# Two blocks' first scores inside the projection stage of a windowed-attention kernel, and the two halves of the value product exchanged

## The chip, the cores and the metric

The kernel runs on one core of a Trainium2 chip. The metric is the device time of one execution in microseconds (us), the median of the runs. The core has five engines that run side by side and are ordered by semaphores alone: TensorE (PE, matrix products into PSUM), VectorE (DVE), ScalarE (ACT), GpSimd (POOL) and SyncE (SP), which here issues every DMA.

## The reference

The input x has 4 sequences of 2048 tokens, 256 wide. Two residual blocks follow each other:

```python
# x: (4, 2048, 256); 16 heads of 16; one shared key head and value head
h = layernorm(x)
q, k, v = h @ Wq.T, h @ Wk.T, h @ Wv.T            # q: 16 heads, k and v: one head of 16
logits = einsum('btnh,bsh->bnts', q, k) / 4
probs  = softmax(where(abs(t - s) <= 64, logits, -1e30))
x = x + einsum('bnts,bsh->btnh', probs, v).reshape(b, t, 256) @ Wf.T + bf
h = layernorm(x)
x = x + h @ W.T + b + h @ (up_aux @ (lora_up @ (lora_down @ down_aux))).T
```

## The kernel before

**Stage 1** (`p1`) runs over 16 tiles of 512 tokens. DVE computes the statistics of tile s + 2 (L722, L727) and normalises it (L749), with a power on POOL in between (L835). PE transposes tile s + 1 (L442) and projects tile s: keys and values together (L432), then queries in two halves (L419). ACT copies each projection out of PSUM, and DVE, ACT and POOL split it into three bf16 parts by subtraction (L735, L637, L844), so that later bf16 products keep fp32's precision. SP stores the parts (L292, L296) and the values (L301) to scratch tensors in HBM and loads x four tiles ahead (L265).

**Stage 2** (`p2`) runs over 64 blocks of 128 tokens, as a software pipeline: in step n, PE computes the scores of block n (`scores`, L489, six batches j of up to three 16-token groups), whose maxima DVE reduces (L780); transposes the maxima's three parts of block n - 1 (L572), which POOL has split (L871 to L877), ACT copies (L677) and SP writes by DMA into three extra rows of the query operand (L360); computes block n - 2's scores again, transposed and with mask and maximum folded in (`scores_t`, L508 and L514), of which ACT takes the exponential (L656, L659); multiplies block n - 3's probabilities by the values (`times_v` L528, `times_rest` L536), with the output projection (L595) and the residual addition on DVE (L806); and finishes block n - 4 (transposition L563, ffn product L578).

**Operands.** A tile of four blocks gets its queries by six DMAs (`q_load`, L318) into `qin` and its keys by seven (`k_load`, L330, L332) into `kt`. A block's queries are copied on ACT into `qs` (L695), block 0's on DVE (L820); its keys are copied on POOL by `keys` into `kg` and `ke` (L857, L859). A block's values come by one DMA (L348) into `vm`; POOL spreads the last group of them into `vbd` (L897).

**PSUM.** `sbank` holds the scores (two banks, shared with stage 1's transpositions), `tbank` the transposed scores, `pvbank` two banks: both halves a of the value product, with the output projection `wfbank` in the upper part of half 0. Stage 1 uses `pvbank` only in its first tiles, for the small weight products.

**Order.** Each engine runs its own program in order; a wait stands in its queue, and what is behind it waits too. `p1_loop` runs tiles up to 13, `between` writes the hand-over out: tile 14, `hand_over(-1)` (keys and queries of block 0), tile 15, block 0's scores (`p2(0, 0)`), the last value transposition (`p1(TILES, 0)`), block 1's (`p2(1, 1)`). Then `p2_loop` runs from block 2, in a loop of eight blocks. SP has an order of its own: `first_tiles` issues the key loads of tile 0 after tile 7's stores, six query loads of tile 0 in twos after tiles 8 to 10, those of tile 1 after tiles 11 to 13, and the keys of tile 1 after tile 14. `stores(n)` writes block n - 2's maxima, `loads(n)` loads operands.

The waits of `times_v`, in their order: the value load, `s_ot` (the half's last reading), `s_x2` (L806 of the block before, which reads `wfbank` in half 0), `s_ex` (two pairs of exponentials), the last two or three again for half 1.

Of the kernel before, what the change touches and what calls it, by code (L numbers as in the profile page):

```python
# [85 lines left out]
def build(nc, x, wq_t, wkv_t, wf_t, bf_rows, wffn_t, b_rows, down_t, up_t, down_aux, up_aux_t,  # L86
# [6 lines left out]
    with ctx:  # L93
# [133 lines left out]
        def p1_loop(engine, step, setup):  # L227
# [8 lines left out]
            for s in range(TILES - SLOTS, TILES - 2):  # L236
                step(s, s % SLOTS)

        def between(p1, p2, hand_over=lambda n: None):

            p1(TILES - 2, SLOTS - 2)
            hand_over(-1)
            p1(TILES - 1, SLOTS - 1)
            hand_over(0)
            p2(0, 0)
            hand_over(1)
            p1(TILES, 0)
            p2(1, 1)
            hand_over(2)
# [10 lines left out]


        @block.sync
        def _(sp):
# [108 lines left out]
            def first_tiles(s):  # L372

                if s == 7:
# [35 lines left out]
        def _(pe):  # L410
            pe.wait_ge(s_early, 16 * EARLY)

            def p1(s, u):
# [13 lines left out]
                if there(pj, TILES):  # L427
# [7 lines left out]
                    mm.then_inc(s_kv, 1)  # L435
                q(0)
                if there(tr, TILES):
# [536 lines left out]
```

## Time and profile before

| | |
|---|---|
| median of 3 runs | 562.21 us (560.27 to 563.56) |
| profiled execution, its own time | 562.26 us |
| its span, first to last instruction | 560.4 us |
| PE busy | 518.9 us (93%) |
| DVE, POOL, ACT busy | 423.8, 380.0, 360.7 us |
| mean granted TensorE clock | 0.97 |
| DMA | 81.11 MB, mean 145 GB/s |

The span goes from the first instruction to the last; the time of the execution has about 1.9 us more around it. A busy share tells how long an engine had work under way, not how fast the work went. The clock is the share of full TensorE speed (2.4 GHz) that the chip granted. A timeline row gives start, duration, engine, line, operation and operands; an idle time in brackets is that of the engine ahead of the row, with what ended it.

### The profile page before, as it was taken

To read this page: it belongs to the slowest core of one execution; us is meant where nothing else is said; L and a number is where in the kernel's file an instruction comes from. 1 tells how busy PE (TensorE), PEld (TensorE's weight loads), DVE (VectorE), ACT (ScalarE), POOL (GpSimd) and SP (SyncE) were. 2 spreads that over 40 slices of the span, in tenths; PEclk is the share of its full clock that TensorE was granted. 3 is DMA by queue.
4 is the path that set the end of the run, shared out by engine and by line. 5 is a ranking of instruction groups with operands and counts; after the bars stand their busy time and mean duration, and the time that the engine had idled before them with its cause. 6 is when DMAs were issued, how large, how long until landed. Compare 5 with 4: busy or idle time off the path is not lost.

```text
span 560.4 us, 16862 instructions
## 1 busy us (share of the span) xinstructions
PE 518.9 (93%) x4700; PEld 348.1 (62%) x4700; DVE 423.8 (76%) x1116; ACT 360.7 (64%) x786; POOL 380.0 (68%) x852
## 2 busy tenths in 40 slices
PE   2999978859999999999999999999999999999995
PEld 2455534435766666777677666666776666677762
DVE  6888857646878877888787877787887788788842
ACT  1666746625776766677677667676777767667752
POOL 1567746744776777777777667777777767777753
PEclk9999979958999999999999999999999999999997
DMA  7599789854656575655556566565755657562211
GB/s 229 173 254 296 227 269 313 267 150 79 136 108 131 127 154 119 125 128 115 132 113 134 114 137 133 118 145 119 140 125 120 145 118 155 115 133 63 61 32 39
DMA packets 144899, 81.11 MB, mean 145 GB/s; under 512 B 101818, under 2 KB 130272, under 8 KB 144864
## 3 DMA queue, kind: packets, MB, share of 16 engines
q1 hardware_dynamic: 144864, 80.69, 60.1%
q8 instruction: 17, 0.28, 0.2%
q14 instruction: 18, 0.15, 0.1%
HBM read 56.12 MB, written 23.76 MB: 143 GB/s over the span
## 4 chain that ended last, share of the span: by engine, by line
PE 79%; issue 7%; POOL 4%; DVE 3%; DMA 3%; SPq 2%; ACT 1%; POOLq 0%; DVEq 0%
PE pvbank L528 12%; PE bank L489 12%; PE qbank L578 11%; PE pvbank L595 11%; PE bank L508 10%; PE pvbank L536 7%; PE qbank L419 3%; PE bank L514 3%; PE qbank L563 3%; PE qbank L585 3%; DMA xt<-in_x 2%; POOL qp L844 2%; POOL rs L835 1%; PE qbank L572 1%; PE bank L442 1%
## 5 line engine op out<-in xcount | busy, mean ns | idle before, releaser
L780 DVE TENSOR_REDUCE mx<-bank 128x3 f32<-128x432 f32 (+1 forms) x384 | 201.0, 552 | 17.8 <-PE bank L489 10.1
L656 ACT ACTIVATE pm<-bank 128x512 f32<-128x512 f32 x256 | 145.8, 600 | 16.3 <-PE bank L508 10.5
L489 PE MATMUL bank<-kg,qs 113*128 113x144 bf16 x1024 | 119.7, 230 | 4.0 <-DVE mx L780 3.5
L489 PEld LDWEIGHTS bank<-kg,qs 113*128 113x128 bf16 x1024 | 82.7, 99 | 39.6 <-issue 22.5
L787 DVE STREAM_TRANSPOSE ot<-pvbank 128x512 f32<-128x512 f32 x64 | 45.9, 717 | 51.9 <-PE pvbank L536 51.9
L508 PE MATMUL bank<-qs,kg 116*128 116x256 bf16 x512 | 78.1, 274 | 5.1 <-DMA qs<-mt 5.0
L528 PE MATMUL pvbank<-pm,vm 128*32 128x256 f32 x1024 | 69.4, 387 | 9.7 <-DVE x L806 2.5
L871 POOL TENSOR_TENSOR mp<-mx,zero 128x16 bf16<-128x16 f32 x64 | 14.2, 222 | 93.0 <-DVE mx L780 93.0
L578 PE MATMUL qbank<-wcen,x2T 128*128 128x256 f32 x256 | 71.5, 402 | 1.0 <-ACT x2T L672 0.9
L595 PE MATMUL pvbank<-wf,onT 128*128 128x256 f32 x256 | 69.0, 392 | 0.5 <-ACT onT L682 0.5
L672 ACT COPY x2T<-qbank 128x256 f32<-128x256 f32 x64 | 23.8, 373 | 70.3 <-PE qbank L563 70.3
L695 ACT COPY qs<-qin 96x1024 f32<-96x1024 f32 x63 | 65.1, 1034 | 0.0
L419 PE MATMUL qbank<-xnT,wq 128*128 128x512 f32 x128 | 64.7, 631 | 0.0
L904 POOL TENSOR_TENSOR ob<-yl,x2b 128x256 f32<-128x256 f32 x64 | 46.6, 728 | 14.4 <-ACT yl L688 10.3
L528 PEld LDWEIGHTS pvbank<-pm,vm 128*32 128x32 f32 x1024 | 31.8, 110 | 34.1 <-issue 26.3
L508 PEld LDWEIGHTS bank<-qs,kg 116*128 116x128 bf16 x512 | 45.4, 98 | 9.6 <-DMA qs<-mt 5.3
L659 ACT ACTIVATE pr<-bank 128x256 f32<-128x256 f32 x64 | 24.6, 385 | 38.8 <-PE bank L514 38.8
L889 POOL TENSOR_TENSOR xr<-xr,bf_bc 128x256 f32<-128x256 f32 x64 | 46.7, 729 | 3.3 <-DMA xr<-in_x 3.3
L578 PEld LDWEIGHTS qbank<-wcen,x2T 128*128 128x128 f32 x256 | 43.8, 190 | 7.2 <-ACT x2T L672 1.7
L881 POOL TENSOR_TENSOR x2b<-x,b_bc 128x256 f32<-128x256 f32 x64 | 46.6, 729 | 1.8 <-DVE x L806 1.6
L806 DVE TENSOR_TENSOR x<-pvbank,xr 128x256 f32<-128x256 f32 x64 | 27.2, 425 | 26.5 <-PE pvbank L595 26.5
L595 PEld LDWEIGHTS pvbank<-wf,onT 128*128 128x128 f32 x256 | 43.5, 190 | 4.6 <-ACT onT L682 1.3
(76 smaller groups left out, 845.7 us busy)
## 6 DMA issues: line engine op xcount, KB each, us to landing
qin<-q_scratch SPq DMA_DIRECT2D x96, 256.0 KB, 4.1
q_scratch<-qp SPq DMA_DIRECT2D x16, 768.0 KB
vm<-v_scratch SPq DMA_DIRECT2D x64, 144.0 KB, 3.2
xt<-in_x SPq DMA_DIRECT2D x16, 512.0 KB, 5.2
xr<-in_x SPq DMA_DIRECT2D x32, 256.0 KB, 4.1
out_y<-ob SPq DMA_DIRECT2D x32, 256.0 KB, 2.4
kt<-k_scratch SPq DMA_DIRECT2D x96, 24.0 KB
k_scratch<-kp SPq DMA_DIRECT2D x16, 96.0 KB
```

The costliest lines, as they stand in the source:

```text
L419: mm = pe.matmul(qbank[:, h], wq[:, c, h * P:(h + 1) * P], xnT[:, par, c], start=(c == 0), stop=(c == FC - 1))
L489: mm = pe.matmul(tile[:, (i - first) * GWIN:(i - first + 1) * GWIN], qs[0:KMASK, u % RING, g, 8 * hp:8 * hp + 8].rearrange("k h q -> k (h ...
L508: mm = pe.matmul(tile[:, i * 256:(i + 1) * 256], kg[0:KALL, sl, 2 * j + i, 0:P // 2].bitcast(BF16), queries(2 * j + i), start=(i == 0), st ...
L528: pe.matmul(pvbank[k * VW:(k + 1) * VW, a, 0:256], vm[:, u % RING, g], pm[:, u % 2, g], start=True, stop=False, skip_group_check=True)
L578: mm = pe.matmul(dbank[:, 0:WIDTH], x2T[:, k], wcen[:, k], start=(k == 0), stop=(k == FC - 1))
L595: mm = pe.matmul(wfbank, onT[:, k], wf[:, k], start=(k == 0), stop=(k == FC - 1))
L656: act.activation(pm[:, par, 2 * j:2 * j + 2].rearrange("p g c -> p (g c)"), tile[:, :], ACT.Exp, scale=SCALE).then_inc(s_ex, 1)
L695: act.copy(qs[0:KROWS, ua % RING], q_rows(ua % BPT, ua // BPT % 2)).then_inc(s_qs, 1)
L780: dve.tensor_reduce(mx[:, u % 2, first:past], sbank[j % 2][:, 0:(past - first) * GWIN].rearrange("p (k c) -> p k c", c=GWIN), AX.X, ALU.ma ...
L881: pool.tensor_tensor(x2b[:], x2[:, u % 2], b_bc[:], ALU.add).then_inc(s_x2b, 1)
L889: pool.tensor_tensor(xr[:, uc % XRING], xr[:, uc % XRING], bf_bc[:], ALU.add).then_inc(s_xb, 1)
L904: pool.tensor_tensor(ob[:, u % 4], yl[:, u % 2], x2b[:], ALU.add).then_inc(s_ob, 1)
```

## The change

Block 0's six batches of scores are issued on PE inside tile 14, two at a time, ahead of the first query half, ahead of the transpositions and ahead of the second half; DVE reduces their maxima there and POOL splits them ahead of tile 14's last query parts. Inside tile 15 follow block 1's first two batches and the transposition of block 0's maxima; block 1's other four batches come after it. All these scores lie in `pvbank`, and so do block 0's transposed maxima. The queries of blocks 0, 1 and 2 are copied on ACT ahead of tiles 13, 14 and 15, and the keys on POOL at the same places. On SP, tile 0's key loads come in two parts after tiles 4 and 5 and its query loads singly after tiles 6 to 11; tile 1's keys come in two parts after tiles 12 and 13, and its query loads only in `loads(0)` to `loads(2)`. The store of block 0's maxima and `loads(0)`, `loads(1)` stand ahead of tile 15's stores. `times_v` goes over half 1 first and waits first for `vbd` and all four pairs of exponentials. Ten waits per block that others imply are dropped or merged on PE.

```diff
+        def score_bank(n, j):
+
+            return pvbank[:, j % 2] if isinstance(n, int) and n < 2 else sbank[j % 2]
+
+        def maxima_bank(m):
+            return pvbank[:, 0] if isinstance(m, int) and m < 1 else trbank
...
-            def k_load(t, par):
+            def k_load(t, par, first=0, past=Q_DMAS):
 
                 if there(t, TILES):
                     at = key_block(t * BPT)
-
-                    wait(sp, s_kc, BPT * (t - 1) + 1)
-                    for copy, part in enumerate(K_PART):
+                    if first == 0:
+
+                        wait(sp, s_kc, BPT * (t - 1) + 1)
+                    for copy in range(first, past):
                         sp.dma_start(kt[copy:KROWS:Q_DMAS, par].bitcast(BF16).rearrange("d (j t) -> d j t", t=P),
-                                     k_scr[0:HD, bass.ds(at, TJ + 2), part]).then_inc(s_k, 16)
-                    sp.dma_start(kt[KROWS:KEDGE, par].bitcast(BF16), edge_row[:, bass.ds(at * P, KT)]
-                                 ).then_inc(s_k, 16)
+                                     k_scr[0:HD, bass.ds(at, TJ + 2), K_PART[copy]]).then_inc(s_k, 16)
+                    if past == Q_DMAS:
+                        sp.dma_start(kt[KROWS:KEDGE, par].bitcast(BF16), edge_row[:, bass.ds(at * P, KT)]
+                                     ).then_inc(s_k, 16)
 
             def loads(n, u):
                 vb, xb_ = n - 1, n
                 t, par = n // BPT + 1, (u // BPT + 1) % 2
-                later = not isinstance(n, int) or n >= BPT
-                if u % BPT < 3 and later:
+                if u % BPT < 3:
                     q_load(t, par, 2 * (u % BPT), 2 * (u % BPT) + 2)
-                if u % BPT == 1 and later:
+                if u % BPT == 1 and (not isinstance(n, int) or n >= BPT):
...
-                if s == 7:
+                if s == 4:
                     sp.wait_ge(s_halo, 16 * 4)
                     for i in range(3):
                         sp.wait_ge(s_stq[i], 16 * S_DMAS)
-                    k_load(0, 0)
-                elif 8 <= s < 11:
-                    q_load(0, 0, 2 * (s - 8), 2 * (s - 7))
-                elif 11 <= s < 14:
-                    q_load(1, 1, 2 * (s - 11), 2 * (s - 10))
-                elif s == 14:
-                    k_load(1, 1)
-
-            for s in range(-2, TILES):
+                    k_load(0, 0, 0, 3)
+                elif s == 5:
+                    k_load(0, 0, 3, 6)
+                elif 6 <= s < 12:
+                    q_load(0, 0, s - 6, s - 5)
+                elif s == 12:
+                    k_load(1, 1, 0, 3)
+                elif s == 13:
+                    k_load(1, 1, 3, 6)
+
+            for s in range(-2, TILES - 1):
...
+            sp.wait_ge(s_mask, 16 * len(masks))
+            stores(2, 2)
             loads(0, 0)
             loads(1, 1)
+            p1(TILES - 1, SLOTS - 1)
             p1(TILES, 0)
-            sp.wait_ge(s_mask, 16 * len(masks))
-            step(2, 2)
-            step(3, 3)
+            stores(3, 3)
+            loads(2, 2)
+            loads(3, 3)
...
             def times_v(n, u):
-                wait(pe, s_v[u % RING], 16 * (n // RING + 1))
-                for a in range(2):
-                    wait(pe, s_ot, n)
+
+                wait(pe, s_vbd, n + 1)
+                wait(pe, s_ex, STU * n + PAIRS)
+                for a in (1, 0):
                     if a == 0:
 
                         wait(pe, s_x2, n)
-                    wait(pe, s_ex, STU * n + 2 * (a + 1))
                     for k in range(HG):
                         g = HG * a + k
                         pe.matmul(pvbank[k * VW:(k + 1) * VW, a, 0:256], vm[:, u % RING, g], pm[:, u % 2, g],
@@ -530,7 +522,6 @@
 
             def times_rest(n, u):
                 wait(pe, s_ex, STU * (n + 1))
-                wait(pe, s_vbd, n + 1)
                 for a in range(2):
                     rows = slice(64 * a, 64 * a + 64)
                     pe.matmul(pvbank[:, a, 0:256], vbd[rows, u % 2].rearrange("p g c -> p (g c)"), pr[rows, u % 2],
@@ -557,8 +548,9 @@
...
                 s(0)
                 if there(e, BLOCKS):
-                    wait(pe, s_x2, e + 1)
-                    wait(pe, s_onT, e + 1)
+
+                    if not there(b, BLOCKS):
+                        wait(pe, s_x2, e + 1)
...
                     wait(pe, s_mp, m + 1)
                     wait(pe, s_x2T, m - 2)
-                    wait(pe, s_mt, m)
                     pe.transpose(trbank[:, 0:P // 2].bitcast(BF16), mp[:].rearrange("p a c -> p (a c)"),
                                  idb[:]).then_inc(s_mtp, 1)
                 if there(e, BLOCKS):
-                    wait(pe, s_x2T, e + 1)
+                    if not there(m, BLOCKS):
+                        wait(pe, s_x2T, e + 1)
                     wait(pe, s_yl, e)
                     for k in range(FC):
                         mm = pe.matmul(dbank[:, 0:WIDTH], x2T[:, k], wcen[:, k], start=(k == 0), stop=(k == FC - 1))
...
                     wait(pe, s_on, b + 1)
                     wait(pe, s_mt, seen(b + 3))
-                    wait(pe, s_x2T, b)
                     for k in range(FC):
                         mm = pe.transpose(trbank[:, k * P:(k + 1) * P], on[:, k], idf[:])
                     mm.then_inc(s_ntp, 1)
@@ -590,7 +581,6 @@
                 s(3)
                 if there(b, BLOCKS):
                     wait(pe, s_onT, b + 1)
-                    wait(pe, s_x2, b)
                     for k in range(FC):
                         mm = pe.matmul(wfbank, onT[:, k], wf[:, k], start=(k == 0),
...
+            def beside_14(k):
+
+                if k == 0:
+                    pe.wait_ge(s_mask, 16 * len(masks))
+                    pe.wait_ge(s_weff, 2)
+                    pe.wait_ge(s_qs, 1)
+                    pe.wait_ge(s_kc, 1)
+                scores(0, 0, 2 * k)
+                scores(0, 0, 2 * k + 1)
+
+            def beside_15(k):
+
+                if k == 0:
+                    pe.wait_ge(s_qs, 2)
+                    pe.wait_ge(s_kc, 2)
+                    scores(1, 1, 0)
+                    scores(1, 1, 1)
+                elif k == 1:
+                    pe.wait_ge(s_mp, 1)
+                    pe.wait_ge(s_mx, NB + 1)
+                    pe.transpose(maxima_bank(0)[:, 0:P // 2].bitcast(BF16), mp[:].rearrange("p a c -> p (a c)"),
+                                 idb[:]).then_inc(s_mtp, 1)
+
+            p1(TILES - 3, SLOTS - 3)
+            p1(TILES - 2, SLOTS - 2, beside_14)
+            p1(TILES - 1, SLOTS - 1, beside_15)
+            p1(TILES, 0)
+            pe.wait_ge(s_mt, 1)
+            for j in range(2, NB):
+                scores(1, 1, j)
+            pe.wait_ge(s_qr, FC * TILES)
+            pe.wait_ge(s_vn, TILES)
...
+            def queries(a, sl):
+                wait(act, s_qin, 16 * Q_DMAS * (a // BPT + 1))
+                wait(act, s_stp, STU * (a - 3))
+                act.copy(qs[0:KROWS, sl % RING], q_rows(sl % BPT, sl // BPT % 2)).then_inc(s_qs, 1)
...
+            queries(0, 0)
+            p1(TILES - 3, SLOTS - 3)
+            queries(1, 1)
+            p1(TILES - 2, SLOTS - 2)
+            queries(2, 2)
+
+            def beside_15():
+                act.wait_ge(s_mtp, 1)
+                maxima(0, 0)
+
+            p1(TILES - 1, SLOTS - 1, beside_15)
...
+            def beside_14(k):
+                for j in (range(0, 2) if k == 0 else range(2, NB)):
+                    maxima(0, 0, j)
+
+            def beside_15(k):
+                if k == 0:
+                    maxima(1, 1, 0)
+                    maxima(1, 1, 1)
+
+            p1(TILES - 3, SLOTS - 3)
+            p1(TILES - 2, SLOTS - 2, beside_14)
+            p1(TILES - 1, SLOTS - 1, beside_15)
+            p1(TILES, 0)
+            for j in range(2, NB):
+                maxima(1, 1, j)
...
+            pool.wait_ge(s_mask, 16 * len(masks))
+            pool.wait_ge(s_k, 16 * K_DMAS)
+            keys(0, 0)
+            p1(TILES - 3, SLOTS - 3)
+            keys(1, 1)
+            p1(TILES - 2, SLOTS - 2, lambda: maxima(0, 0))
+            keys(2, 2)
+            p1(TILES - 1, SLOTS - 1)
```

## Rows read from the trace of the kernel before

**Rows 1.** The page: engine table and its costliest groups (busy, mean ns; idle before).

```profile
PE 518.9 (93%) x4700; PEld 348.1 (62%) x4700; DVE 423.8 (76%) x1116; ACT 360.7 (64%) x786; POOL 380.0 (68%) x852
...
L780 DVE TENSOR_REDUCE mx<-bank 128x3 f32<-128x432 f32 (+1 forms) x384 | 201.0, 552 | 17.8 <-PE bank L489 10.1
```

**Rows 2.** Timeline of a steady block: start us, us, engine, line, count, idle before.

```profile
308.18 0.42 DVE L806 TENSOR_TENSOR x<-pvbank,xr 128x256 f32<-128x256 f32 x1 [0.31 <-PE pvbank L595]
...
308.32 0.40 PE L514 MATMUL bank<-qs,ke 116*32 116x256 bf16 x8
...
308.85 1.07 PE L528 MATMUL pvbank<-pm,vm 128*32 128x256 f32 x16
```

**Rows 3.** Timeline of a block behind a loop boundary.

```profile
221.76 0.42 DVE L806 TENSOR_TENSOR x<-pvbank,xr 128x256 f32<-128x256 f32 x1 [0.46 <-PE pvbank L595]
...
222.44 0.85 PE L528 MATMUL pvbank<-pm,vm 128*32 128x256 f32 x12 [0.29 <-DVE x L806]
```

**Rows 4.** Chain that ended last, steady stretch: start us, us, what.

```profile
308.72 0.13 issue
```

**Rows 5.** List of waits, whole span: total us, times, longest us.

```profile
PE pvbank L528 <- DVE x L806: 2.5, 8, 0.4
```

**Rows 6.** Timeline of stage 1: statistics of x tiles; ACT ends tile 12.

```profile
60.78 1.39 DVE L722 BATCH_NORM_STATS2 st<-xt 128x6 f32<-128x256 f32 x4
...
66.19 1.39 DVE L722 BATCH_NORM_STATS2 st<-xt 128x6 f32<-128x256 f32 x4
...
74.92 1.40 DVE L722 BATCH_NORM_STATS2 st<-xt 128x6 f32<-128x256 f32 x4 [3.33 <-DMA xt<-in_x]
...
94.00 0.62 ACT L637 CAST qp<-qr 128x512 bf16<-128x512 f32 x1 [0.60 <-DVE qr L735]
...
95.38 1.41 DVE L722 BATCH_NORM_STATS2 st<-xt 128x6 f32<-128x256 f32 x4 [1.42 <-DMA xt<-in_x]
```

**Rows 7.** Timeline of the SP queue: key loads, and a store of v.

```profile
65.21 4.90 SPq L330 DMA_DIRECT2D kt<-k_scratch  x6
...
90.86 0.56 SPq L301 DMA_DIRECT2D v_scratch<-vn  x1
```

**Rows 8.** Windows: PE, PEld, DVE, ACT, POOL busy; clock; DMA share; GB/s.

```profile
74.00:76.00 2.00, 0.54 (x2) 0.00 (x0) 1.08 (x4) 0.07 (x1) 0.00 (x0) 1.00 1.04 408
...
78.00:80.00 2.00, 2.00 (x18) 1.15 (x19) 1.84 (x5) 1.30 (x3) 1.02 (x4) 0.50 0.86 171
...
120.00:122.00 2.00, 0.00 (x0) 0.00 (x0) 0.00 (x0) 0.00 (x0) 0.00 (x0) 0.50 0.92 193
```

**Rows 9.** Timeline of the hand-over.

```profile
98.29 0.30 PE L426 MATMUL bank<-idf,kvS 128*128 128x128 f32 x1 [1.46 <-DVE vn L742]
...
104.28 3.70 PE L419 MATMUL qbank<-xnT,wq 128*128 128x512 f32 x8
...
104.89 2.72 POOL L844 TENSOR_TENSOR qp<-qr,qp 128x512 bf16<-128x512 f32 x2 [0.90 <-ACT qp L637]
...
123.36 1.03 PE L508 MATMUL bank<-qs,kg 116*128 116x256 bf16 x4 [5.01 <-DMA qs<-mt]
...
135.54 1.07 PE L528 MATMUL pvbank<-pm,vm 128*32 128x256 f32 x16
```

**Rows 10.** Chain, hand-over: the first DMA of the maxima.

```profile
120.93 2.38 DMA qs<-mt
```

**Rows 11.** Timeline of a steady block: query copy, score weights, diagonal values.

```profile
302.43 1.03 ACT L695 COPY qs<-qin 96x1024 f32<-96x1024 f32 x1
...
303.86 0.18 PEld L489 LDWEIGHTS bank<-kg,qs 113*128 113x128 bf16 x3 [0.33 <-issue]
...
306.02 0.45 POOL L897 TENSOR_TENSOR vbd<-vm,ownmask 128x128 f32<-128x128 f32 x1
```

**Rows 12.** Tile qin: issue ns (min/median/max), and time to landing.

```profile
L318 SPq DMA_DIRECT2D qin<-q_scratch x96: 567/618/1586, 74.5 to 495.0; - x96
...
DMA to landing us min/median/max: 3.4/4.1/8.0
```

More of the change, by code:

```diff
@@ L235, in p1_loop @@
                     step(SLOTS * i + u, u)
-            for s in range(TILES - SLOTS, TILES - 2):
+            for s in range(TILES - SLOTS, TILES - 3):
                 step(s, s % SLOTS)
[L239 to L249, printed above, removed]
+        def score_bank(n, j):
+            return pvbank[:, j % 2] if isinstance(n, int) and n < 2 else sbank[j % 2]
+        def maxima_bank(m):
+            return pvbank[:, 0] if isinstance(m, int) and m < 1 else trbank
         def p2_loop(engine, step, first=2, last=BLOCKS + 5):
@@ L659, in exps, with maxima @@
                     act.activation(pr[:, par], tile[:, 0:256], ACT.Exp, scale=SCALE).then_inc(s_ex, 1)
+            def maxima(m, par):
+                act.copy(mt[:, par], maxima_bank(m)[0:PARTS * UNITS, 0:P // 2].bitcast(BF16)).then_inc(s_mt, 1)
+            def queries(a, sl):
+                wait(act, s_qin, 16 * Q_DMAS * (a // BPT + 1))
+                wait(act, s_stp, STU * (a - 3))
+                act.copy(qs[0:KROWS, sl % RING], q_rows(sl % BPT, sl // BPT % 2)).then_inc(s_qs, 1)
             def p2(n, u):
@@ L676, in p2 @@
                     wait(act, s_m[(u - 3) % RING], 16 * ((m - 2) // RING + 1))
-                    act.copy(mt[:, (u - 1) % 2], trbank[0:PARTS * UNITS, 0:P // 2].bitcast(BF16)).then_inc(s_mt, 1)
+                    maxima(m, (u - 1) % 2)
                 ex(1)
@@ L692, in p2 @@
                 if there(a, BLOCKS):
-                    wait(act, s_qin, 16 * Q_DMAS * (a // BPT + 1))
-                    wait(act, s_stp, STU * (a - 3))
-                    act.copy(qs[0:KROWS, ua % RING], q_rows(ua % BPT, ua // BPT % 2)).then_inc(s_qs, 1)
-            def hand_over(n):
-                if n == 0:
-                    act.wait_ge(s_qs, 1)
-            between(p1, p2, hand_over)
+                    queries(a, ua)
+            queries(0, 0)
[7 more added lines that the diff above has]
+            p1(TILES - 1, SLOTS - 1, beside_15)
             p2_loop(act, p2)
@@ L768, in _, with maxima @@
             p1_loop(dve, p1, setup)
+            def maxima(n, par, j):
+                first, past = BATCHES[j]
+                wait(dve, s_sc, NB * n + j + 1)
+                if j == 0:
+                    wait(dve, s_mp, n - 1)
+                dve.tensor_reduce(mx[:, par, first:past],
+                                  score_bank(n, j)[:, 0:(past - first) * GWIN].rearrange("p (k c) -> p k c", c=GWIN),
+                                  AX.X, ALU.max).then_inc(s_mx, 1)
             def p2(n, u):
@@ L775, in mx_ @@
                     if there(n, BLOCKS):
-                        first, past = BATCHES[j]
-                        wait(dve, s_sc, NB * n + j + 1)
-                        if j == 0:
-                            wait(dve, s_mp, n - 1)
-                        dve.tensor_reduce(mx[:, u % 2, first:past],
-                                          sbank[j % 2][:, 0:(past - first) * GWIN].rearrange("p (k c) -> p k c", c=GWIN),
-                                          AX.X, ALU.max).then_inc(s_mx, 1)
+                        maxima(n, u % 2, j)
                 if there(b, BLOCKS):
@@ L861, in keys, with maxima @@
                     kt[0:KEDGE, sl // BPT % 2, past:past + P // 2].rearrange("k (j o q) -> k j o q", o=2, q=GQ // 2)).then_inc(s_kc, 1)
+            def maxima(m, par):
+                m_ = mx[:, par]
+                wait(pool, s_mx, NB * (m + 1))
+                wait(pool, s_mtp, m)
+                pool.tensor_tensor(mp[:, 0], m_, zero16[:], ALU.add).then_inc(s_mp1, 1)
+                wait(pool, s_mp1, m + 1)
+                pool.tensor_tensor(mr[:, 0], m_, mp[:, 0], ALU.subtract).then_inc(s_mr1, 1)
+                wait(pool, s_mr1, m + 1)
+                pool.tensor_tensor(mp[:, 1], mr[:, 0], zero16[:], ALU.add).then_inc(s_mp2, 1)
+                wait(pool, s_mp2, m + 1)
+                pool.tensor_tensor(mp[:, 2], mr[:, 0], mp[:, 1], ALU.subtract).then_inc(s_mp, 1)
             def p2(n, u):
```

49 lines of the change are left out of this document (13 added, 36 removed).

## The prediction, made before the changed kernel was run

> **What bounds the kernel now.** I read the page's engine table first: PE is busy 93% of the span [rows 1], so the questions are where PE still stands idle and what each stage waits for. The kernel has three stretches. Stage 1 (16 tiles) lasts to about 108 us, the hand-over to about 135 us, and then some 60 blocks pass at one period.
>
> In the steady stretch the timeline of one block [rows 2] and that of a block behind a loop boundary [rows 3] must be read start against start, since matmul ends are modelled. The batch L514 starts at 308.32, the first value matmul L528 at 308.85. The residual addition L806, whose wait stands ahead of the first L528, ends at 308.18 + 0.42 = 308.60: L528 comes 0.25 us behind it. Behind a loop boundary L806 ends 222.18 and L528 starts 222.44, again 0.26 behind, although there L806 is 0.15 us later against L514 (L514 starts 221.75). L528 follows L806, not L514. The chain of waits writes the same gap as 0.13 us of "issue" in a normal block [rows 4], and the list of waits shows L806 as releaser in 8 more cases, 2.5 us together [rows 5]. All else in the steady chain is PE behind PE. From block 1's values to those of rows 2 are 26 blocks in 308.85 - 135.54 us [rows 2, 9]: 6.67 each, with three loop boundaries; 6.62 without them.
>
> In stage 1 a tile's statistics start 5.41 us after the last tile's (60.78, 66.19). Tile 12's start at 74.92 and tile 15's at 95.38 [rows 6], where four periods of 5.41 from 66.19 would give 87.8: 7.6 us are lost. The SP queue shows why [rows 7]: six key loads take 4.90 us from 65.21, and tile 12's x load stands behind them. Tile 15's statistics waited for their x load too (1.42 us), beside two query loads a tile. The granted clock was 0.50 (1.2 of 2.4 GHz) in 78 to 80 us, after PE had been busy 0.54 us of 2 in 74 to 76 [rows 8].
>
> In the hand-over tile 14's first PE instruction starts at 98.29. The first transposed scores start at 123.36 after 5.01 us of waiting for the DMA of the maxima, block 1's values at 135.54 [rows 9]. From 98.29 to 135.54 is 37.3 us. That DMA was issued only at 120.93 and landed in 2.38 us [rows 10]: until then SP issued the second tile's key loads and the last tiles' stores, which stand ahead of it in its program. The clock was 0.50 in 120 to 122 [rows 8].
>
> **The change, part by part.** All sums go against the profiled execution, 562.26 us (span 560.4, 1.9 around it), which is 0.05 from the median 562.21.
>
> (a) Value halves exchanged. The first eight L528 now go to half 1, which L806 doesn't read. What they wait for instead are the four pair exponentials, which were waited for before too, and vbd, which POOL writes in the block before (306.02 + 0.45 [rows 11], 2.4 us early). L806's wait moves behind eight matmuls, 1.07 / 2 = 0.53 us, and is met by then (308.60 + 0.25 against 308.72 + 0.53). So 53 blocks gain 0.13 us and the 8 of rows 5 their 2.5: 6.9 + 2.5 = 9.4 us [rows 4, 5]. Lower end 0 (if the gap is an issue cost of another kind). Upper end: the last of L514's eight matmuls starts some 7/8 of 0.40 in, so L528 can't come before 308.67: 0.18 per block, and 0.05 more in each of the 8, 9.5 + 2.9 = 12.4. I take 9.4, by the chain's row. What is late next? The queries' copy on ACT ends 302.43 + 1.03 = 303.46, the scores' weight load starts 303.86 [rows 11]: 0.4 us of slack, and both sides move together with L514.
>
> The Trainium skill's page "Perfetto Trace Analysis" ("Tensor Engine Instruction (MATMUL, LD_WEIGHTS)") says that a matmul's reported end is estimated from its size. By that, 0.13 is a gap to an estimate and the start-to-start reading (0.18) would be the truer; the sum of (a) would be 12.4, the upper end above, and the rows can't decide it.
>
> (b) Implied waits left out. About ten PE waits per block go or merge. Where several waits stand ahead of L572, L578 and L595, the steady chain shows PE behind PE with no gap. So I cost this at nothing, -1 to +1 us.
>
> (c) Key and query loads moved in stage 1. The key loads of tile 0 go in two halves behind tiles 4 and 5 (2.45 us each, half of 4.90 [rows 7], hence no longer in one piece), query loads singly behind tiles 6 to 11, the second tile's queries behind the hand-over. Each half can delay an x load by up to some 2 us, of which the prefetch hides part: I take 1 us for both (0 to 3). For the denser DMA of one query load a tile another 1 us (0 to 2). That leaves tile 15's statistics at 87.8 + 2 = 89.8.
>
> (d) Queries of block 0 copied on ACT ahead of tile 13, where before DVE did it after tile 14. ACT then waits for the last query load. In the old run the v store of that place ends 90.86 + 0.56 = 91.42 [rows 7], the query load would go out there and land after 4.1 us (median; 8.0 at most) [rows 12], at 95.5, and ACT ends tile 12 at 94.62 [rows 6]. With a shorter period (5.41 instead of (95.38 - 74.92) / 3 = 6.8) ACT comes up to 1.4 us sooner; I take 0.7: it waits 1.6 us (5.5 at the worst) and copies 1.03. Slack of tile work hides some of it: 2.2 us net (0.5 to 5). The other two copies and the two key copies on POOL lie where POOL has no more rs to compute; 0.4 us. So tile 14 begins on PE near 98.29 - 7.6 + 2 + 2.2 + 0.4 = 95.3: stage 1 gives 3.0 us (7 to 0).
>
> (e) The hand-over. Tiles 14 and 15 took 9.7 us on PE (98.29 to 107.98 [rows 9]). Block 0's scores add 2.2 us to that, since four of their six batches wait for a reduction of 0.55 [rows 1]; block 1's first two batches and the maxima's transposition about 0.5 (an estimate from those rows). Its other four batches are paced by reductions, 4 x 0.55 = 2.2, and the edges take another 1.0: block 2 begins 15.6 us after tile 14's first instruction. SP then has no key loads in its way. It waits for tile 14's last remainder, which POOL ended at 104.89 + 2.72, +9.3 [rows 9], and now ends near +11.4 behind block 0's scores, issues three stores in about 2.1 us and the maxima at +13.5, landing at +15.9 with the 2.38 of rows 10: 0.3 us late. Block 2 takes 4.2 us to +20.1. Next late is block 0's v load, which SP issues behind four query loads (0.62 to 1.25 us each [rows 12]) and an x load of 0.5, at +17.3 to +19.8. It lands some 3.4 us later, the least of rows 12, and needs vbd's 0.45 on POOL: +21 to +23.7. I take +22: a wait of 1.6, and this is where the new order of waits (vbd first) bites, with values and block 3's scores queued behind. Then 5.3 us (a period of 6.6 less the ffn and one transposition), with 0.8 for block 1's maxima, queued behind the same loads and tile 15's stores, and 0.5 for block 4's queries: block 1's values start at +28.6. At half clock for a part of it, as in 120 to 122 before [rows 8], 2.5 more; I count half, so +29.9 (+27 to +37). Against 37.3 the hand-over gives 7.4 us (10 to 0).
>
> Sum: 562.26 - 9.4 - 3.0 - 7.4 = 542.5 us.
>
> A page speaks against (d) and (e): the Trainium skill's "TensorE: Matmul & The Clock Gate" (Part 1: The HAM clock gate) has the half clock as the default and activity as what releases it. The trace agrees: 0.50 after the idle stretch at 74 to 76 [rows 8]. A wait for the last query load is such a stretch; the last rival below prices it from rows.
>
> **Rivals.** (1) The gap ahead of L528 isn't L806's: only stage 1 and hand-over count, 562.3 - 10.4 = 551.9. Against: L528 keeps 0.25 in both kinds of block. (2) SP stays the brake of the hand-over: v and block 1's maxima come as late as the old queue let them, tile 13 eats stage 1's gain, and the exchange alone is left, with 1 us: 562.3 - 10.4 = 551.9 too, told from (1) by the period. For: 5.01 us of waiting for the same queue before [rows 9]. (3) Slower. The wait of ACT ahead of tile 13 lasts its worst 5.5 us, PE idles, the clock falls to half as at 78 us, and tiles 13 to 15 and blocks 0 to 3 run at half. Stage 1's gain is gone (98.3), the 15.6 grow by the 9.5 us that the query matmuls (4 x 1.9) and the rest take more, block 1 and the values of block 0 take the old 135.54 - 123.36 = 12.2 [rows 9], and waits 3.5 and 2.4: 98.3 + 43.2 = 141.5, 6.0 behind the old 135.5. With the exchange this still ends at 558.9; it becomes slower than before only where the exchange gives under 6 us (with none of it 568).
>
> **How the numbers follow.** The forecast's mechanism in all its parts 0.64 (its own range 536 to 548), rival (1) 0.13, rival (2) 0.12, rival (3) 0.11, of which 0.07 end slower and 0.03 within the bound; of (1) and (2) 0.02 end within it. Changes under 0.5% (2.8 us) can't be told from none. The range of 535 to 556 leaves out rival (3)'s slower half and the ends of the others. Faster 0.88, same 0.05, slower 0.07.
>
> **What would show it.** Steady period 6.62 falling to 6.49 or 6.44, with no L806 ahead of L528; if it stays 6.62, (a) is wrong. Tile 15's statistics near 90 and no dip of the clock near 78; an ACT wait for qin ahead of tile 13 of 1 to 3 us. Block 0's scores between tile 14's matmuls, block 1's values at 122 to 128. A clock of 0.50 in 95 to 125 with a late qin or vm would be rival (3).

## The result, and the profile after

The changed kernel takes 542.74 us (median of 4 runs, 541.47 to 544.90) against 561.57 for the kernel before beside it (4 runs): ratio 0.967, 95% interval 0.962 to 0.971. Run again in a later comparison (e8 below) it took 543.11, ratio 0.966 (0.962 to 0.970). Its profiled execution is 543.51 us with a span of 541.7, 1.8 us around it. The forecast of 542.5 and the result agree, but not term by term: about 17 of the 19 us come from the steady blocks, of which the forecast had put only 9.4, and 0.6 us from stage 1 and the hand-over, of which it had put 10.4. The rest, under 1 us, lies behind the last block's values.

The page of the changed kernel, engine table and granted clock in 40 slices:

```profile
PE 507.2 (94%) x4700; PEld 342.7 (63%) x4700; DVE 422.4 (78%) x1115; ACT 360.9 (67%) x787; POOL 387.1 (71%) x852
...
PEclk9999999785999999999999999999999999999999
```

PE is busy 11.7 us less than in rows 1 in a span 18.7 us shorter. The clock's dip lies in the slices from about 95 to 135 us and is no smaller than the hand-over's dip before; the other dip, near 78 us [rows 8], is gone.

Timeline of a steady block of the changed kernel (L845 is the old L806, L506 the old L514, L520 the old L528), to be laid beside rows 2:

```profile
307.99 0.42 DVE L845 TENSOR_TENSOR x<-pvbank,xr 128x256 f32<-128x256 f32 x1 [0.30 <-PE pvbank L585]
...
308.13 0.40 PE L506 MATMUL bank<-qs,ke 116*32 116x256 bf16 x8
308.25 0.66 PEld L520 LDWEIGHTS pvbank<-pm,vm 128*32 128x32 f32 x16
308.36 0.82 PE L520 MATMUL pvbank<-pm,vm 128*32 128x256 f32 x12
```

The first value matmul starts 0.23 us behind the first L506, where it was 0.53, and 0.05 us ahead of the end of L845, which it used to follow by 0.25. It starts inside L506's modelled 0.40 us. So the gap was 0.30 us, not the 0.13 between modelled ends [rows 4].

The hand-over of the changed kernel in the timeline (L756 statistics of tile 15, L689 ACT's query copy, L426 tile 14's first PE instruction, L500 the old L508), beside rows 6 and 9:

```profile
90.93 1.41 DVE L756 BATCH_NORM_STATS2 st<-xt 128x6 f32<-128x256 f32 x4
...
94.66 1.04 ACT L689 COPY qs<-qin 96x1024 f32<-96x1024 f32 x1 [3.22 <-DMA qin<-q_scratch]
...
97.35 0.44 PE L426 MATMUL bank<-idf,kvS 128*128 128x128 f32 x1 [3.70 <-DVE vn L777]
...
99.43 3.71 PE L419 MATMUL qbank<-xnT,wq 128*128 128x512 f32 x4
...
117.19 0.98 PE L500 MATMUL bank<-qs,kg 116*128 116x256 bf16 x4 [0.82 <-DMA qs<-mt]
...
125.18 1.93 PE L520 MATMUL pvbank<-pm,vm 128*32 128x256 f32 x16 [3.55 <-POOL vbd L950]
...
134.92 1.04 PE L520 MATMUL pvbank<-pm,vm 128*32 128x256 f32 x16
```

Tile 15's statistics come 4.5 us earlier than in rows 6, but tile 14 begins only 0.9 us earlier (97.35 for 98.29): ACT waited 3.22 us for the query load. The four query matmuls at 99.43 then take 3.71 us, twice the 1.9 of four at full clock (3.70 for eight in rows 9). The first transposed scores come 6.2 us earlier than before, and of that 0.6 is left at block 1's values (134.92 for 135.54).

Windows of the changed kernel (us of PE, PEld, DVE, ACT, POOL; granted clock; DMA share; GB/s), and two pieces of its chain that ended last:

```profile
98.00:100.00 2.00, 2.00 (x23) 1.47 (x16) 1.97 (x5) 1.39 (x4) 1.37 (x2) 0.50 0.03 5
...
112.00:114.00 2.00, 1.08 (x9) 0.52 (x7) 0.95 (x4) 1.30 (x3) 1.02 (x4) 1.00 1.06 393
114.00:116.00 2.00, 0.77 (x7) 0.48 (x8) 1.89 (x5) 0.62 (x1) 2.00 (x2) 1.00 0.40 71
116.00:118.00 2.00, 1.18 (x11) 0.78 (x9) 1.12 (x2) 0.22 (x1) 0.94 (x5) 0.82 1.01 251
118.00:120.00 2.00, 1.94 (x14) 1.25 (x13) 0.61 (x1) 1.90 (x5) 0.00 (x0) 0.50 1.05 230
...
126.00:128.00 2.00, 2.00 (x16) 0.70 (x8) 0.00 (x0) 0.00 (x0) 1.43 (x5) 0.50 0.96 261
```

```profile
89.56 5.08 DMA qin<-q_scratch
...
117.82 6.72 DMA vm<-v_scratch
```

The clock fell twice. The first fall follows ACT's wait for the query load, which left PE idle for 3.70 us ahead of 97.35; it was 0.50 in 98 to 100 us, where the DMA engines moved 5 GB/s. The second came before the wait for the v load (3.55 us, from 121.6 us on), not behind it: the clock was 0.82 in 116 to 118 us and 0.50 from 118 us, after a thin stretch in which PE was busy 1.08, 0.77 and 1.18 of each 2 us. There the last four batches of block 1's scores waited for their reductions (1.60 us the longest) and the first transposed scores for the maxima's DMA (0.82 us). With the wait for v in the middle, the clock stayed at 0.50 until 134 us. The v load, 144 KB, took 6.72 us to land; four query loads and an x load had been issued just ahead of it, and without the four it took 4.7 us (e6).

**Where the time went.** The start of block 1's values splits the run; "blocks" is the way from there to block 63's values, 62 blocks.

| kernel | block 1's values | blocks | commonest period | median us, ratio (95%) |
|---|---|---|---|---|
| before | 135.54 | 412.1 | 6.62 | (560.1 to 562.0 beside the others) |
| changed | 134.92 | 394.8 | 6.30 | 542.74, 0.967 (0.962 to 0.971) |
| e1 exchange alone | 134.07 | 397.9 | 6.35 | 546.04, 0.975 (0.973 to 0.977) |
| e2 waits alone | 134.74 | 402.9 | 6.46 | 551.88, 0.985 (0.983 to 0.987) |
| e3 both, old hand-over | 133.62 | 394.9 | 6.30 | 544.17, 0.972 (0.970 to 0.975) |
| e4 changed, old halves | 138.12 | 402.6 | 6.46 | 551.53, 0.982 (0.979 to 0.986) |
| e5 query copies later | 134.83 | 395.1 | 6.30 | 542.82, 0.967 (0.962 to 0.971) |
| e6 query loads earlier | 128.06 | 395.6 | 6.30 | 537.91, 0.960 (0.956 to 0.964) |
| e7 e5 and e6 | 133.94 | 395.2 | 6.30 | 540.22, 0.961 (0.958 to 0.964) |
| e8 changed, again | 134.87 | 394.9 | 6.30 | 543.11, 0.966 (0.962 to 0.970) |
| e9 two waits swapped | 135.20 | 406.8 | 6.51 | 556.72, 0.992 (0.988 to 0.995) |
| e10 e6, qin complete earlier | 126.33 | 394.8 | 6.30 | 535.64, 0.953 (0.950 to 0.956) |
| e11 e10, maxima first | 125.16 | 395.0 | 6.30 | 537.13, 0.957 (0.953 to 0.960) |
| e12 e11, ACT's order | 126.97 | 394.1 | 6.23 | 534.53, 0.951 (0.948 to 0.954) |

### The profile page after: what moved, and what is told of

Its sections match the earlier page's. It is cut to its first block, busy times and chain, and to the rows that moved or that the text cites. A ratio compares the mean times of both kernels' runs of the same rounds, so it can differ in the third digit from the quotient of the medians.

```text
span 541.7 us, 16490 instructions
## 1 busy us (share of the span) xinstructions
PE 507.2 (94%) x4700; PEld 342.7 (63%) x4700; DVE 422.4 (78%) x1115; ACT 360.9 (67%) x787; POOL 387.1 (71%) x852
## 4 chain that ended last, share of the span: by engine, by line
PE 55%; SPq 20%; DMA 10%; issue 7%; POOL 3%; ACT 2%; DVE 2%; POOLq 0%; ACTq 0%; DVEq 0%
SPq L325 9%; PE bank L481 8%; PE bank L500 8%; PE pvbank L585 7%; PE pvbank L520 7%; PE qbank L570 7%; DMA qs<-mt 5%; PE pvbank L527 5%; PE qbank L419 4%; SPq L312 3%; PE bank L506 3%; DMA xt<-in_x 2%; SPq L355 2%; PE qbank L576 2%; PE qbank L555 2%
## 5 line engine op out<-in xcount | busy, mean ns | idle before, releaser
L811 DVE TENSOR_REDUCE mx<-bank 128x3 f32<-128x432 f32 x372 | 194.7, 551 | 17.6 <-PE bank L481 11.3
L678 ACT ACTIVATE pm<-bank 128x512 f32<-128x512 f32 x256 | 145.8, 600 | 21.7 <-PE bank L500 17.2
L481 PE MATMUL bank<-kg,qs 113*128 113x144 bf16 x992 | 114.7, 228 | 0.8 <-DVE mx L811 0.7
L481 PEld LDWEIGHTS bank<-kg,qs 113*128 113x128 bf16 x992 | 80.0, 98 | 36.8 <-issue 20.2
L500 PE MATMUL bank<-qs,kg 116*128 116x256 bf16 x512 | 79.0, 277 | 4.5 <-DMA qs<-mt 4.1
L520 PE MATMUL pvbank<-pm,vm 128*32 128x256 f32 x1024 | 67.6, 383 | 3.6 <-POOL vbd L950 3.6
L570 PE MATMUL qbank<-wcen,x2T 128*128 128x256 f32 x256 | 69.6, 394 | 0.9 <-ACT x2T L702 0.9
L689 ACT COPY qs<-qin 96x1024 f32<-96x1024 f32 x64 | 66.1, 1033 | 3.2 <-DMA qin<-q_scratch 3.2
L500 PEld LDWEIGHTS bank<-qs,kg 116*128 116x128 bf16 x512 | 45.2, 98 | 11.1 <-issue 5.8
L939 POOL TENSOR_TENSOR rs<-ve,neghalf 128x1 f32<-128x1 f32 x64 | 45.7, 715 | 5.5 <-POOL ve L936 1.0
L845 DVE TENSOR_TENSOR x<-pvbank,xr 128x256 f32<-128x256 f32 x64 | 27.2, 425 | 27.3 <-PE pvbank L585 27.3
```

The lines of the kernel that those rows point to most:

```text
L481: mm = pe.matmul(tile[:, (i - first) * GWIN:(i - first + 1) * GWIN], qs[0:KMASK, u % RING, g, 8 * hp:8 * hp + 8].rearrange("k h q -> k (h ...
L500: mm = pe.matmul(tile[:, i * 256:(i + 1) * 256], kg[0:KALL, sl, 2 * j + i, 0:P // 2].bitcast(BF16), queries(2 * j + i), start=(i == 0), st ...
L520: pe.matmul(pvbank[k * VW:(k + 1) * VW, a, 0:256], vm[:, u % RING, g], pm[:, u % 2, g], start=True, stop=False, skip_group_check=True)
L570: mm = pe.matmul(dbank[:, 0:WIDTH], x2T[:, k], wcen[:, k], start=(k == 0), stop=(k == FC - 1))
L678: act.activation(pm[:, par, 2 * j:2 * j + 2].rearrange("p g c -> p (g c)"), tile[:, :], ACT.Exp, scale=SCALE).then_inc(s_ex, 1)
L689: act.copy(qs[0:KROWS, sl % RING], q_rows(sl % BPT, sl // BPT % 2)).then_inc(s_qs, 1)
```

## The experiments

Three sets of four kernels, each set on one chip with the kernel before beside it.

### The steady blocks: e1 to e4 and e9

**e1**, the exchange alone, in the kernel before:

```diff
-                for a in range(2):
+                for a in (1, 0):
                     wait(pe, s_ot, n)
```

> The kernel before with one edit: the value product goes over half 1 first. All waits and the old hand-over stay. Theory A (the exchange alone makes the steady gain): the period of a steady block falls from 6.62 us to 6.30 to 6.35, the time from 561.6 to about 544 (61 blocks x 0.3 = 18). Theory B (the prediction's size: the exchange is worth 0.13 to 0.18 us a block and the dropped waits the rest): period 6.44 to 6.49, time 550 to 553. Theory C (the dropped waits alone make the gain): 6.6, time 561.

Measured: 546.04 us, blocks 14.2 us shorter than before, commonest period 6.35. That is theory A's period, at 14 us and not 18, because more blocks now stand at over the commonest period. Between 140 and 520 us PE waits for the maxima's DMA 8 times, 2.5 us together, where the kernel before has no such wait. Its steady block:

```profile
301.68 0.42 DVE L806 TENSOR_TENSOR x<-pvbank,xr 128x256 f32<-128x256 f32 x1 [0.30 <-PE pvbank L595]
...
301.82 0.40 PE L514 MATMUL bank<-qs,ke 116*32 116x256 bf16 x8
...
302.05 1.04 PE L528 MATMUL pvbank<-pm,vm 128*32 128x256 f32 x16
```

0.23 us from L514 to L528 here too: the whole 0.30 of that gap is the exchange's, with all the old waits in place.

**e2**, the waits alone, in the kernel before (the other implied waits as in the diff ahead of the prediction):

```diff
-                wait(pe, s_v[u % RING], 16 * (n // RING + 1))
-                for a in range(2):
-                    wait(pe, s_ot, n)
+                wait(pe, s_vbd, n + 1)
+                wait(pe, s_ex, STU * n + PAIRS)
+                for a in (0, 1):
                     if a == 0:
                         wait(pe, s_x2, n)
-                    wait(pe, s_ex, STU * n + 2 * (a + 1))
```

> The kernel before with the implied waits left out and the merged ones ahead of the value product (vbd and four pairs of exponentials first), half 0 still first, old hand-over. Theory A: no change, 561 to 562, since the wait for the residual addition stays ahead of the first value matmul; period 6.6. Theory B: 551 to 556, period 6.45 to 6.53. Theory C: 544.

Measured: 551.88 us, period 6.46. Theory A fell in this half: the waits alone are worth 9.2 us of blocks, as theory B has it. So A's number holds for the exchange and B's for the waits, and neither theory for both. The steady block shows where:

```profile
303.78 0.42 DVE L802 TENSOR_TENSOR x<-pvbank,xr 128x256 f32<-128x256 f32 x1 [0.30 <-PE pvbank L591]
...
303.92 0.40 PE L514 MATMUL bank<-qs,ke 116*32 116x256 bf16 x8
...
304.35 1.07 PE L527 MATMUL pvbank<-pm,vm 128*32 128x256 f32 x16
```

The first value matmul follows the residual addition by 304.35 - 304.20 = 0.15 us instead of 0.25. Of the 0.16 us a block, 0.10 is here; the other 0.06 lies between the rest of the matmuls. One place that the rows show is the ffn product, which loses one of its two waits: it starts 0.12 us behind the short transposition ahead of it in the kernel before (304.96 and 305.08) and 0.05 us behind it here (300.66 and 300.71). That wait wasn't tested by itself.

**e3**, both steady edits with the old stage 1 and hand-over.

> The kernel before with both steady edits (exchange and waits), old stage 1 and old hand-over. Theory D (the moved scores and loads gave next to nothing, as the traces' 135.54 against 134.92 us for block 1's values say): 542 to 544, within 0.3% of the changed kernel. Rival E (the hand-over's new order is worth the predicted 7 us or more, and the trace of the changed kernel shows an unlucky execution): 549 or more.

Measured: 544.17 us; blocks 394.9 us, as in the changed kernel. The two gains overlap (14.2 + 9.2 = 23.4 singly, 17.2 together), since most of the waits' gain is at the gap that the exchange closes. Theory D is borne out: 544.17 is 0.3% from 542.74. Rival E's 549 is far off. The two ratios, 0.972 (0.970 to 0.975) and 0.967 (0.962 to 0.971), come from different sets, and their intervals touch; whether all the rest of the change gives up to 3 us, as the ratios read, or nothing, as the traces do, stays open. In the profiled executions e3 reaches block 1's values 1.3 us earlier than the changed kernel.

**e4**, the changed kernel with `for a in (0, 1)` in the value product.

> The changed kernel with the value halves in the old order, 0 first; all else of the change stays. Theory A: the gap ahead of the first value matmul comes back, period 6.6, time 560 to 562 (542.7 + 18). Theory B: period 6.45 to 6.5, time 551 to 554. Theory C: 543 to 545.

Measured: 551.53 us (0.979 to 0.986), period 6.46 as in e2. These are theory B's numbers and not A's. Without the exchange the changed kernel keeps the waits' gain only.

**e9** tests e2's reading by itself: no wait removed, two of them in the other order.

```diff
+                    wait(pe, s_ex, STU * n + 2 * (a + 1))
                     if a == 0:
                         wait(pe, s_x2, n)
-                    wait(pe, s_ex, STU * n + 2 * (a + 1))
```

> The kernel before with two waits of the value product changing places: the exponentials' wait ahead of the residual addition's, so that the one that is met last stands last in PE's queue. No wait is removed. Theory H (a wait that is already met costs PE about 0.1 us when it stands behind the one that stalled the queue; that is the 0.10 of the 0.16 us by which the dropped waits shorten a block): L528 follows L806 by 0.15 us, not 0.25; period 6.52 us; time 560 - 6 = 554 to 555. Rival I (the number of waits in PE's program counts, wherever they stand): no change, 560 to 561, period 6.62.

Measured: 556.72 us, ratio 0.992 (0.988 to 0.995), period 6.51.

```profile
306.12 0.42 DVE L806 TENSOR_TENSOR x<-pvbank,xr 128x256 f32<-128x256 f32 x1 [0.30 <-PE pvbank L595]
...
306.27 0.40 PE L514 MATMUL bank<-qs,ke 116*32 116x256 bf16 x8
...
306.69 1.07 PE L528 MATMUL pvbank<-pm,vm 128*32 128x256 f32 x16
```

306.69 - 306.54 = 0.15 us, as in e2. The exponentials that the moved wait asks for had ended long before: in the kernel before at 305.62 + 0.60 = 306.22, 2.4 us ahead of the end of L806. So theory H holds: a wait that has long been met costs PE 0.1 us when it stands behind the one that stalls the queue, and moving it ahead of that one hides it. Rival I is out.

### Stage 1 and hand-over: e5 to e8 and e10 to e12

**e5**, the changed kernel with the query copies of blocks 0, 1 and 2 one tile later on ACT:

```diff
-            queries(0, 0)
             p1(TILES - 3, SLOTS - 3)
-            queries(1, 1)
+            queries(0, 0)
             p1(TILES - 2, SLOTS - 2)
-            queries(2, 2)
+            queries(1, 1)
...
             p1(TILES - 1, SLOTS - 1, beside_15)
+            queries(2, 2)
             p2_loop(act, p2)
```

> The changed kernel with ACT's copies of blocks 0, 1 and 2's queries one tile later (ahead of tiles 14 and 15 and behind 15). Theory F (the wait of 3.22 us for qin ahead of tile 13 lets PE idle and halves its clock from 97 to 103 us, and both reach the end): no such wait, clock 1.00 in 96 to 104, block 1's values 4 to 7 us earlier than 134.92, time 537 to 540. Rival G (the hand-over's end is set by the v load and the maxima's DMAs behind SP's queue, whatever tile 13 does): those DMAs move up with the tiles too, but their waits grow by part of it; 540.5 to 542.7.

Measured: 542.82 us, no gain, so theory F's numbers failed here. The list of waits, 88 to 138 us, and a window tell why:

```profile
PE pvbank L481 <- ACT qs L689: 5.8, 2, 3.5
```

```profile
96.00:104.00 8.00, 5.30 (x18) 3.08 (x19) 2.18 (x5) 2.79 (x6) 3.10 (x4) 0.59 0.56 157
```

The wait for qin is gone, but a new one of the same size has come: block 0's scores stand in PE's queue ahead of tile 14's query matmuls and want `qs`, which ACT copies only after all of its work on tile 13, at 97.41. PE stood still for 3.5 us and the clock fell all the same. The edit moved the stall from ACT to PE and didn't remove it, so it decides nothing between F and G.

**e6**, the changed kernel with the second tile's query loads in SP's empty stretches behind tiles 12 and 13:

```diff
-                if u % BPT < 3:
+                if u % BPT < 3 and (not isinstance(n, int) or n >= BPT):
...
                 elif s == 12:
                     k_load(1, 1, 0, 3)
+                    q_load(1, 1, 0, 2)
                 elif s == 13:
                     k_load(1, 1, 3, 6)
+                    q_load(1, 1, 2, 6)
```

> The changed kernel with the second tile's six query loads issued behind tiles 12 and 13, where SP and the DMA engines stood idle, and not behind the first maxima. Theory G: the v load of block 0 goes out 2.5 us earlier and lands in 3.4 us, not 6.7, so the wait ahead of its vbd (PE idle 3.55 us) is gone, block 1's maxima come 2 to 4 us earlier, the clock stays up: 536 to 539. Rival F (tile 13's wait counts, this doesn't): 541 to 543.

Measured: 537.91 us (ratio 0.960 against 0.966 of e8 beside it; the intervals overlap by 0.002), and block 1's values at 128.06 us, 6.8 earlier than in e8. Theory G's mechanism shows in the timeline: block 0's values wait for no `vbd` any more. The v load went out at 114.39 instead of 117.82 and took 4.7 us, where 3.4 was expected.

```profile
116.79 1.04 PE L502 MATMUL bank<-qs,kg 116*128 116x256 bf16 x4 [1.34 <-DMA qs<-mt]
...
121.08 1.92 PE L522 MATMUL pvbank<-pm,vm 128*32 128x256 f32 x16
...
128.06 1.04 PE L522 MATMUL pvbank<-pm,vm 128*32 128x256 f32 x16
```

```profile
116.00:118.00 2.00, 1.21 (x8) 0.96 (x8) 0.42 (x1) 0.56 (x2) 0.54 (x2) 0.53 1.20 341
...
122.00:124.00 2.00, 2.00 (x23) 0.86 (x16) 0.29 (x1) 0.66 (x1) 1.92 (x6) 0.76 0.94 202
```

One part of theory G failed: the clock didn't stay up. It fell at 116 us here too, with no wait of PE for v, and block 0's values ran at half clock (1.92 us for 16). But it was back in 122 to 124 us and not at 134. Of the 6.8 us, 4.1 are there at block 0's values (121.08 for 125.18) and 2.8 come behind them (6.98 us to the next values, not 9.74), where the half clock covers less of the way.

**e7**, both.

> Both edits of e5 and e6 together. If each removes a wait on the same path, one behind the other, they add up: 532 to 536, block 1's values at 123 to 128, as the prediction had them. If the clock's fall is what either avoids, the second adds little: 536 to 539.

Measured: 540.22 us, block 1's values at 133.94. Both readings missed their numbers. In the trace it is 5.9 us worse than e6 alone; the intervals of the times overlap (0.958 to 0.964 against 0.956 to 0.964). PE's waits for the query copy are e5's (5.9 us in two), and in the trace they cost most of what e6 gains.

**e8**, the changed kernel itself beside them.

> The changed kernel itself, beside the others on the same chip, as their base: 541 to 545 against 560 to 562 of the kernel before.

Measured: 543.11 us, as expected.

**e10**, e6 with the last two query loads of tile 0 both behind tile 10:

```diff
-                elif 6 <= s < 12:
+                elif 6 <= s < 10:
                     q_load(0, 0, s - 6, s - 5)
+                elif s == 10:
+                    q_load(0, 0, 4, 6)
```

> e6 with tile 0's last two query loads both behind tile 10, not 10 and 11. Theory F: ACT no longer waits 3.2 us for qin ahead of tile 13, PE's clock stays at 1.00 through 96 to 104, tile 14 begins 2.5 to 3.5 us earlier than 97.6, and block 1's values come at 123 to 126, not 128.06: time 534 to 536. Rival J (tile 15's x load, now behind two query loads, comes late and takes the place of the wait): no gain, 537 to 539.

Measured: 535.64 us, ratio 0.953 (0.950 to 0.956), against e6's 0.960 (0.956 to 0.964) from another chip; the intervals just touch. Block 1's values come at 126.33, 1.7 us earlier than in e6 and 0.3 us outside theory F's numbers. Timeline and window:

```profile
91.62 1.04 ACT L693 COPY qs<-qin 96x1024 f32<-96x1024 f32 x1
92.58 1.41 DVE L760 BATCH_NORM_STATS2 st<-xt 128x6 f32<-128x256 f32 x4 [1.52 <-DMA xt<-in_x]
...
95.49 0.30 PE L430 MATMUL bank<-idf,kvS 128*128 128x128 f32 x1 [1.56 <-DVE vn L781]
```

```profile
96.00:104.00 8.00, 6.35 (x48) 3.30 (x37) 5.65 (x13) 4.87 (x11) 5.22 (x12) 1.00 0.77 209
```

ACT copies the queries without waiting and the clock stays at 1.00, as theory F has it. Rival J is there too, in small: tile 15's x load is now waited for, 1.52 us, so that tile 14 begins 2.1 us earlier than e6's 97.60 and not 2.5 to 3.5. The second fall of the clock stayed: 0.61 in 114 to 116 us, after PE had been busy 0.54 of 2 us in 112 to 114.

**e11**, e10 with block 0's maxima stored ahead of tile 14's three stores.

> e10 with the store of block 0's maxima ahead of tile 14's three stores on SP. In e6 it went out at 112.75 and landed 3.99 us later, behind a query store of 768 KB; the transposed scores waited 1.34 us. If that wait is on the path: it goes, 1 to 2.5 us off e10 (532.5 to 535). Rival: tile 14's stores, now behind it, push the v load and block 1's maxima back by the same: no change against e10.

Measured: 537.13 us. The intervals of e10 and e11 overlap, and the medians differ the other way than block 1's values (125.16 against 126.33). No gain or loss can be told. The trace shows the rival's mechanism: the transposed scores no longer wait for the maxima's DMA (2.26 us in e10), but block 0's values wait 1.72 us for `vbd`.

**e12**, e11 with ACT's query copy ahead of the fifth exponential:

```diff
                 ex(3)
-                ex(4)
                 if there(a, BLOCKS):
                     queries(a, ua)
+                ex(4)
```

> e11 with ACT's copy of the next block's queries ahead of the fifth exponential in every block. The first scores of a block now start 0.07 us later behind L527 than in the shortest blocks, and the query copy ends 0.13 us ahead of them. If that copy sets them, the period goes from 6.30 to 6.23: 61 blocks x 0.07 = 4 us off e11. Rival: the exponential now comes a microsecond later than its reader wants it (L527 waits up to 0.4 us): slower by 10 us or more.

Measured: 534.53 us, and the commonest period 6.23, not 6.30: the query copy did set the first scores. The rival fell; the exponential is still in time. Of the expected 4 us the way of the blocks shows 0.9 (394.1 against 395.0). Every fourth block, at 6.6 to 6.9, gives most of the rest back: there the maxima's DMA stands behind six key loads on SP (4.33 us at 211.33), and a shorter period only makes its wait longer. Between 140 and 520 us PE waits for that DMA 5.8 us in 12 times, against 3.8 in e11. e12 has the lowest median of the study, 4.9% below the kernel before. Against the changed kernel's 0.967 its interval of 0.948 to 0.954 lies clear, but against e10's and e11's it doesn't.

## Why the prediction was right, and where it wasn't

The total was right; the terms weren't. The steady blocks gave 7.9 us more than forecast, stage 1 and the hand-over 9.8 us less, and the two errors cancelled. That is luck, and the number 542.5 is no evidence for the sum behind it.

**(a) The exchange.** The reading that L528 follows L806 was right, and it is what found the gain: start against start in two kinds of block. Its size was wrong. The step that failed is the upper end, "the last of L514's eight matmuls starts some 7/8 of 0.40 in, so L528 can't come before 308.67". With nothing to wait for it comes 0.23 us in (e1, and the changed kernel), at what would be 308.55. The gap was 0.30 a block; 9.4 was forecast with 12.4 as its end, and e1 measured 14.2. The period fell to 6.30 where 6.49 or 6.44 had been named as the sign. Start-to-start reading was the right instinct, but the bound was built on a modelled end. The Trainium skill's page "TensorEngine Tiling (Array Packing)" (section Tiling Modes) has a 128x32 tiling as four tiles that work independently. The trace agrees with the page, though no run varies the width of one product: four matmuls with 128 columns of weights and the same 256 elements pass in 0.44 us (L508 at 306.43, the next L489 at 306.87), 0.11 us each, while L514's eight, 32 columns wide, pass in 0.23 us, 0.03 each.

**(b) The implied waits.** Costed at nothing, -1 to +1 us. They are worth 9.2 us by themselves (e2) and 3.0 on top of the exchange (397.9 - 394.9). The argument was that other places with several waits show no gap in the chain. It missed that these places weren't stalled: a wait that is met costs 0.1 us when it stands behind one that has just been met late (e9). Ahead of the first value matmul it costs nothing once PE has matmuls under way: with all the old waits in place e1 has the same 0.23 us as the changed kernel. That this holds at every place isn't shown, since about 0.05 us a block of the waits' gain lies elsewhere, part of it perhaps behind the short transposition (e2).

**(c) The loads in stage 1.** Right in kind and near in size: statistics of tile 15 at 90.93, forecast 89.8, and no dip of the clock near 78 us, as the prediction had it.

**(d) The query copy ahead of tile 13.** The wait was named, at 1.6 us with 5.5 as the worst; it was 3.22. The net cost was forecast as 2.2; from 90.93 + 2.9 (the old distance to tile 14's first PE instruction) to 97.35 it was 3.5. Stage 1 gave 0.9 us, forecast 3.0: 1.1 us of the difference is (c)'s and 0.9 is here, where 2.2 + 0.4 stood against 3.5. What the forecast's middle left out was the half clock that this wait brings to tile 14, which is paid in (e).

**(e) The hand-over.** This is the term that failed outright: 37.6 us from tile 14's first PE instruction to block 1's values, forecast 29.9, before 37.3. Three sizes were wrong. Tile 14 ran partly at half clock (3.71 us for four query matmuls), and block 2 began at 115.83, +18.5, not +15.6. In e10, with the clock at 1.00 there, it begins at +16.8 (95.49 to 112.24): 1.7 us are the clock's and 1.2 the part's own. The v load was issued at 117.82, +20.5, and landed after 6.72 us, not 3.4: values at +27.8, not +22. And from block 0's values to the next took 9.74 us instead of 5.3 and some waits, at half clock. The clock had fallen at 116 to 118 us, ahead of the wait for v, and came back at 134; without that wait it fell as well but was back by 124, and the way took 6.98 (e6). So the wait for v didn't bring the half clock, it made it last. The row taken for the landing was the least of a view of the query loads, while the loads beside it were known from the change itself.

**The rivals.** Rival (1) is excluded by e1. Rival (2), SP as the brake and the exchange alone as gain, describes the hand-over best and had its price right for that part; its time of 551.9 missed because (a) and (b) were twice as large. The middle of rival (3) happened as well: the wait ahead of tile 13, then the half clock, and a second fall in the thin stretch ahead of block 2. e10 shows the first of the two clock falls to be avoidable: no wait for qin, clock 1.00 in 96 to 104 us. The second is there in e6, e10, e11 and e12 too, and what would remove it stays open. e6 shows the wait for v to be one of order on SP. Together they bring block 1's values to 126.33, inside the 122 to 128 that the prediction had named.

The Trainium skill's "TensorE: Matmul & The Clock Gate" (Part 1: The HAM clock gate), which has activity as what releases the half clock, was cited as speaking against the change. The windows of the changed kernel agree: 0.50 in 98 to 100 us behind PE's idle 3.70 us, and 0.50 from 118 us behind the thin stretch of 112 to 118 us.

## What to carry to other kernels

Read a suspected wait start against start in two kinds of block, and don't bound what is left without it by modelled ends: time the same matmuls where nothing holds up the next. In a queue, put the wait that is met last at the end of the row, directly ahead of its instruction, and drop those behind it that others imply. When work is moved into a stretch that the DMA queue feeds, list every transfer ahead of the one that is wanted: a small load issued behind four large ones lands behind them, and where PE stands still for it, the clock can make the wait dearer than its length.

## What the runs showed of the hardware that wasn't expected

- A wait long met, standing behind one that is met late, costs PE 0.10 us (0.25 against 0.15 us from the end of the addition to the first matmul: kernel before against e2 and e9).
- Eight 116x32 by 256 bf16 matmuls pass in 0.23 us start to start, though their modelled ends cover 0.40.
- A load of 144 KB that lands in 3.4 us (median) took 6.72 us behind four loads of 256 KB and one of x, and 4.7 us without the four (e6).
- The granted clock fell to 0.50 behind a stretch in which PE was partly busy: 1.08, 0.77 and 1.18 of each 2 us in 112 to 118 us of the changed kernel. Later PE stood still for 3.55 us, and the clock was back only at 134 us; in e6, without that wait, by 124.
